# Patch embedding, latent attention and routed experts on one core: first patch tile normalised ahead of its transposes, attention scores handled in two pairs of banks

**Profiler page.** One profiled execution on the slowest core, in us unless ns is written; L12 is line 12 of the kernel. 1 busy time (PEld: TensorE's weight loads), 2 busy tenths in 40 slices (PEclk: granted clock), 3 DMA queues, 4 the chain that ended last, 5 costly groups with the idle time before them and its releaser, 6 DMA issues.

```text
span 423.6 us, 9195 instructions
## 1 busy us (share of the span) xinstructions
PE 392.6 (93%) x3677; PEld 341.1 (81%) x3677; DVE 243.8 (58%) x534; ACT 185.7 (44%) x311; POOL 153.6 (36%) x220
## 2 busy tenths in 40 slices
PE   3988998999998779989999999999999999999993
PEld 2876777777787667979999899989999999999982
DVE  4788777777767783445873255663434434444352
ACT  5334436757756545458533364232323223222230
POOL 3272214465254313655632142333323333233330
PEclk9999999999999999989999999999999999999998
DMA  7740000020221122133002112012221101122001
GB/s 204 227 148 24 13 3 23 7 77 3 76 77 34 46 76 49 44 96 99 23 22 47 24 43 68 24 23 49 37 66 31 44 24 43 25 66 46 22 1 44
DMA packets 14210, 22.21 MB, mean 52 GB/s; under 512 B 1887, under 2 KB 12331, under 8 KB 14040
## 3 DMA queue, kind: packets, MB, share of 16 engines
q1 hardware_dynamic: 14168, 21.63, 18.7%
HBM read 19.09 MB, written 1.93 MB: 50 GB/s over the span
## 4 chain that ended last, share of the span: by engine, by line
PE 72%; DVE 10%; ACT 6%; issue 3%; POOL 3%; DMA 2%; SPq 1%; POOLq 0%; DVEq 0%; ACTq 0%
PE ring L89 12%; PE ring L90 11%; PE ring L91 11%; PE proj_a L89 4%; PE proj_a L90 4%; PE proj_a L91 4%; ACT probs L764 4%; PE trans L89 3%; PE trans L91 3%; PE trans L90 3%; PE ring L1555 3%; PE psY L1568 2%; DMA praw<-in_patches 2%; DVE mx L1075 2%; PE ring L1525 2%
## 5 line engine op out<-in xcount | busy, mean ns | idle before, releaser
L657 POOL TENSOR_TENSOR hf<-sg,wu 128x456 f32<-128x456 f32 x64 | 74.6, 1171 | 147.4 <-DVE wu L1297 107.2
L89 PE MATMUL ring<-x2h,expert_w_hi 128*128 128x456 f32 x252 | 93.1, 369 | 0.0
L90 PE MATMUL ring<-x2h,expert_w_lo 128*128 128x456 f32 x252 | 92.8, 368 | 0.0
L91 PE MATMUL ring<-x2l,expert_w_hi 128*128 128x456 f32 x252 | 92.3, 366 | 0.0
L1297 DVE TENSOR_TENSOR wu<-ring,wb 128x456 f32<-128x456 f32 x63 | 39.4, 631 | 83.8 <-PE ring L91 77.3
L880 ACT ACTIVATE sg<-ring 128x456 f32<-128x456 f32 x63 | 34.6, 551 | 108.6 <-PE ring L91 108.6
L1304 DVE TENSOR_TENSOR hl<-hf,hh 128x456 fp32r<-128x456 f32 x64 | 53.4, 839 | 28.1 <-ACT hh L887 26.0
L887 ACT CAST hh<-hf 128x456 fp32r<-128x456 f32 x64 | 36.2, 572 | 37.5 <-POOL hf L657 37.3
L89 PEld LDWEIGHTS ring<-x2h,expert_w_hi 128*128 128x128 f32 x252 | 47.3, 188 | 4.8
L91 PEld LDWEIGHTS ring<-x2l,expert_w_hi 128*128 128x128 f32 x252 | 47.3, 188 | 4.8
L90 PEld LDWEIGHTS ring<-x2h,expert_w_lo 128*128 128x128 f32 x252 | 47.3, 188 | 4.4
(11 more groups left out here) (255 smaller groups left out, 700.9 us busy)
## 6 DMA issues: line engine op xcount, KB each, us to landing
wb<-routing_rows SPq DMA_DIRECT2D x32, 228.0 KB, 3.1
stage<-in_expert_weights SPq DMA_DIRECT2D x8, 768.0 KB, 4.3
out_tokens<-res SPq DMA_DIRECT2D x8, 228.0 KB
praw<-in_patches SPq DMA_DIRECT2D x5, 324.0 KB
h<-in_txt SPq DMA_DIRECT2D x2, 616.0 KB
raw<-in_attn_weights SPq DMA_DIRECT2D x1, 1024.0 KB, 13.3
wproj<-in_W_proj SPq DMA_DIRECT2D x1, 768.0 KB, 6.8
h<-emb SPq DMA_DIRECT2D x16, 36.0 KB
```

What stands on the lines that cost most here:

```text
L89: pe.matmul(out, whi, xhi, start=first, stop=False)
L90: pe.matmul(out, wlo, xhi, start=False, stop=False)
L91: return pe.matmul(out, whi, xlo, start=False, stop=last)
L657: pool.tensor_tensor(hf[m][:, :], sg[m][:, :], wu[m][:, :], ALU.mult).then_inc(hf_ready, 1)
```

**Old kernel.**

| what | before |
|---|---|
| time, median of 3 runs | 426.22 us (425.05 to 427.15) |
| profiled execution | 425.33 us, span 423.6 us |
| TensorE busy | 392.6 us (93%) |
| VectorE busy | 243.8 us (58%) |
| ScalarE busy | 185.7 us (44%) |
| GpSimd busy | 153.6 us (36%) |
| maximum over four banks (L1075) | 16 times, mean 2053 ns |
| exponential over four banks (L764) | 16 times, mean 1693 ns |
| granted TensorE clock, mean | 0.993 |

**Computes.**

```python
z = layernorm(patches, ln1_g, ln1_b) @ W_proj + b_proj      # 36 x 768 -> 36 x 256
h = concat([cls, layernorm(z, ln2_g, ln2_b)]) + pos_emb
h = concat([h, txt])                                         # 114 x 256 per image
x = layernorm(h)
c_kv = x @ W_dkv.T;  q = x @ W_dq.T @ W_uq.T                 # k_eff, v_eff from the weights
h = h + softmax(causal(q k_eff c_kv / sqrt(16))) c_kv v_eff
x = layernorm(h)
h = h + sum_e weights[e] * ((silu(x @ Wg[e]) * (x @ Wu[e])) @ Wd[e])
```

**Change tried.** The first tile is normalised in full before its transposes, and the weight and the bias of that norm come in with the copies out of PSUM; its product takes W_proj itself. The two rows come from one product series with two output rows, go to DRAM, and come back over 108 partitions. The order of the input DMAs and of the opening on all engines is another, and TensorE gets 16 extra transposes at the start. In the attention, scores, maxima and exponentials are handled in two pairs of banks: a first step computes the first pair of the next image's scores with the second pair of the last image's transposed scores, a second step the other way round; mdiag has two buffers. The splitting of expert weights on ScalarE and GpSimd is cut into thirds and starts at image 2.

```diff
-        whole = psum("ring", 2048)
-        ring = [whole[:, i * 1024:(i + 1) * 1024] for i in range(2)]
+        ring = [psum(f"ring{i}", 1024) for i in range(2)]
...
-        mdiag = sb(attention, "mdiag", [128, NB, T], F32R)
+        mdiag = [sb(attention, f"mdiag{b}", [128, NB, T], F32R) for b in range(2)]
...
+            patches_in(2)
             text(0)
-            patches_in(4)
             sp.wait_ge(cls_made, 1)
             sp.dma_start(h[0:1, :, :], cls[0:1, 2:3, :].to_broadcast([1, NI, C])).then_inc(cls_put, 16)
+            patches_in(3)
+            sp.wait_ge(crow_ready, 1)
+            sp.dma_start(rscratch, crow_row[0:2, :]).then_inc(crow_out, 16)
+            sp.wait_ge(crow_out, 16)
+            sp.dma_start(crow[:, :, :].rearrange("p a c -> p (a c)"), rscratch.rearrange("a c -> (a c)").partition_broadcast(TW)).then_inc(crow_in, 16)
...
+                if t == 0:
+                    for k in range(PT):
+                        at = (k // 3) * 512 + (k % 3) * w
+                        act.activation(pT[0][:, k * w:(k + 1) * w], ring[0][:, at:at + w], ACT.Identity,
+                                       scale=column[:, k:k + 1], bias=column[:, PT + k:PT + k + 1]).then_inc(pT_ready, 1)
...
-            act.wait_ge(mean_ready, 1)
-            act.activation(pn[:, :], praw[:, 0, :], ACT.Identity, bias=offset[0:TW, 0:1]).then_inc(pn_ready, 1)
+            act.wait_ge(first_scale, 1)
+            norm(pn[:, :], praw[:, 0, :], rstd, offset, P_COL[0]).then_inc(pn_ready, 1)
+            act.wait_ge(column_in, 16)
             patches_out(0)
-            act.wait_ge(column_in, 16)
             act.wait_ge(wproj_in, 16)
             for k in range(PT):
                 act.activation(wg[:, k, :], wproj[:, k, :], ACT.Identity, scale=column[:, k:k + 1]).then_inc(wg_ready, 1)
-            patches_out(1)
             act.wait_ge(blocks_ps, 1)
             act.copy(keys[:, :], trans[:, 0:T]).then_inc(blocks_ready, 1)
             act.copy(later[:, :], trans[:, T:2 * T]).then_inc(blocks_ready, 1)
+            patches_out(1)
+            act.wait_ge(crow_ps, 1)
+            act.copy(crow_row[0:2, :], psY[0:2, 0:C]).then_inc(crow_ready, 1)
+            embeddings_normalised(0)
...
-            def exponentials(n):
-                act.wait_ge(st_ps, n + 1)
+            def exponentials(n, a):
+                act.wait_ge(st_ps, 2 * n + a + 1)
                 after(act, pv_ps, n)
-                act.activation(probs[:, :, :], banks(), ACT.Exp).then_inc(exp_done, 1)
-
-            def weights_high(e):
+                act.activation(probs[:, 2 * a:2 * a + 2, :], pair(a), ACT.Exp).then_inc(exp_done, 1)
...
-                if t:
-                    dve.wait_ge(scales_ready, (1, 1, 3, 3, 5)[t - 1])
-                    dve.wait_ge(crow_ready, 1)
+                if t == 0:
+                    dve.wait_ge(rows_in, 16)
+                    dve.wait_ge(emb_ps, 1)
+                    dve.tensor_tensor(z[0:w, 0, :], embed_bank(0), rows[0:w, 0, :], ALU.add).then_inc(z_ready, 1)
+                    return
+                if t > 0:
+                    dve.wait_ge(scales_ready, (1, 1, 1, 5, 5)[t - 1])
                     dve.wait_ge(z_ready, t)
                     step.join()
...
-            step.join()
-            dve.tensor_scalar(offset[0:TW, 0:1], one_col(mv[0:TW, 0:1, 0:1]), -1.0, None, ALU.mult).then_inc(mean_ready, 1)
-            rsqrt(TW, slice(0, 1), mv, rstd, offset, nt, False)
+            rsqrt(TW, slice(0, 1), mv, rstd, offset, nt)
+            dve.sem_inc(first_scale, 1)
...
-            patch_moments(2)
-            seeds(0)
-            dve.wait_ge(brow_ps, 1)
-            dve.wait_ge(rows_in, 16)
-            step.then(dve.tensor_tensor(brow[:, :], psY[0:TW, 0:C], rows[:, 0, :], ALU.add))
             embedded(0)
             embedding_moments(0)
             norm_chain(Z_COL[0], Z_COL[0] + 1)
             dve.sem_inc(ln2_ready, 1)
+            patch_moments(2)
             patch_moments(3)
-            embedded(1)
-            embedding_moments(1)
-            seeds(1)
-            patch_moments(4)
-            seeds(2)
+            seeds(0)
+            dve.wait_ge(crow_in, 16)
+            step.then(dve.tensor_tensor(crow[:, 1, :], crow[:, 1, :], rows[:, 0, :], ALU.add))
             dve.wait_ge(text_in[0], 16)
             dve.wait_ge(cls_put, 16)
             tokens_in(0)
             token_moments(0, 3)
-            norm_chain(H_COL[0], Z_COL[1])
-            dve.sem_inc(ln2_ready, 1)
+            seeds(1)
+            embedded(1)
+            embedding_moments(1)
+            seeds(2)
...
-            def maximum(n):
+            def maximum(n, a):
                 after(dve, m_ps, n)
-                dve.wait_ge(s_ps, n + 1)
-                dve.tensor_reduce(by_strip(mx[:, :])[:, :, 0:NB], banks().rearrange("p b (j k) -> p b j k", j=NB),
-                                  AX.X, ALU.max).then_inc(max_done, 1)
+                dve.wait_ge(s_ps, 2 * n + a + 1)
+                dve.tensor_reduce(by_strip(mx[:, :])[:, 2 * a:2 * a + 2, 0:NB],
+                                  pair(a).rearrange("p b (j k) -> p b j k", j=NB), AX.X, ALU.max).then_inc(max_done, 1)
 
             def maxima_out(n):
                 dve.wait_ge(m_ps, n + 1)
-                after(dve, st_ps, n)
-                dve.tensor_tensor(mdiag[:, :, :], trans[:, 0:T].unsqueeze(1).to_broadcast([128, NB, T]),
+                after(dve, st_ps, 2 * n - 2)
+                dve.tensor_tensor(mdiag[n % 2][:, :, :], trans[:, 0:T].unsqueeze(1).to_broadcast([128, NB, T]),
...
-            def weight_row(ps, first, done):
+            def weight_rows():
 
                 pe.wait_ge(column_in, 16)
                 pe.wait_ge(wproj_in, 16)
                 for k in range(PT):
-                    last = pe.matmul(ps[0:TW, 0:C], column[:, first + k:first + k + 1].to_broadcast([128, TW]), wproj[:, k, :],
+                    last = pe.matmul(psY[0:2, 0:C], column[:, 0:2 * PT].rearrange("p (a k) -> p k a", a=2)[:, k, :], wproj[:, k, :],
                                      start=(k == 0), stop=(k == PT - 1))
-                last.then_inc(done, 1)
+                last.then_inc(crow_ps, 1)
...
+            warm(16)
             patch_transposes(0)
-            weight_row(psY, PT, brow_ps)
             embed(0)
+            weight_rows()
             patch_transposes(1)
-            weight_row(proj_b, 0, crow_ps)
+            key_weights()
             embed(1)
+            latent_weights()
             patch_transposes(2)
-            key_weights()
             embed(2)
...
+            def step_a(n):
+
+                if n + 1 < NI:
+                    keys_wait(n + 1)
+                    if n == 0:
+                        pe.wait_ge(max_done, 1)
+                    else:
+                        pe.wait_ge(exp_done, 2 * n - 1)
+                    block_masks(0)
+                if n > 0:
+                    pe.wait_ge(mdiag_ready, n)
+                    pe.wait_ge(max_done, 2 * n + 2)
+                    maxima_and_masks(n - 1, 1)
+                triangles((causal if n + 1 < NI else None, causal_t if n > 0 else None))
+                for j in range(NB):
+                    if j % 2 == 0 and n + 1 < NI:
+                        two_heads(n + 1, 0, j // 2)
+                    if n > 0:
+                        one_head(n - 1, 1, j)
...
+            def step_b(n):
+
+                pe.wait_ge(mdiag_ready, n + 1)
+                if n + 1 < NI:
+                    pe.wait_ge(max_done, 2 * n + 3)
+                else:
+                    pe.wait_ge(exp_done, 2 * n - 1)
+                maxima_and_masks(n, 0)
                 if n == 0:
+                    pe.wait_ge(max_done, 2)
                 else:
+                    pe.wait_ge(exp_done, 2 * n)
+                if n + 1 < NI:
+                    block_masks(1)
+                    triangles((causal_t, causal))
+                else:
+                    maxima_and_masks(n, 1)
+                    triangles((causal_t, causal_t))
+                for j in range(NB):
+                    one_head(n, 0, j)
+                    if n + 1 == NI:
+                        one_head(n, 1, j)
+                    elif j % 2 == 0:
+                        two_heads(n + 1, 1, j // 2)
...
+                step_a(n)
                 if n % 2 == 1:
                     p = (n + 3) // 2
                     if p < G:
+                        latents(p, (0,))
                 else:
+                    if n == 10:
+                        logits_back(0)
                     p = (n + 2) // 2
                     if p < G:
                         project_qk(p, 0)
+                    if p + 1 < G:
+                        tokens_transposed(p + 1)
+                    if p < G:
                         project_qk(p, 1)
                     if n == 14:
+                        pe.wait_ge(wh_ready, PIECES)
                         pe.wait_ge(wl_ready, PIECES)
```

(99 more changed lines are left out.)

459 lines of the change are left out of this document (208 added, 251 removed).

**After the run.** Slower: a run takes 4.6% more time than it did.

| what | before | after |
|---|---|---|
| time, median of 4 runs each, on one chip | 425.89 us (425.05 to 427.15) | 444.85 us (443.48 to 449.32) |
| ratio | | 1.046, 95% interval 1.038 to 1.054 |
| profiled execution, its span | 425.33 us, 423.6 us | 443.48 us, 441.8 us |
| TensorE busy | 392.6 us (93%) | 403.4 us (91%) |
| VectorE busy | 243.8 us (58%) | 239.5 us (54%) |

The kernel is slower by 19 us. One of the experiments, the fourth, has no ratio, because three of its four runs lay more than 1.5% above its fastest; its runs are given one by one.

The account below looks back on a forecast made before the run. Hand-overs between TensorE, VectorE and ScalarE were taken to bound the first 166 us, TensorE's expert work the rest. From 426.2 us, less 3 (opening), 6 (attention) and 3 (last images), came 414, put at 413 us, range 405 to 421.

Parts of the forecast that it names:

- Only the first 166 us can change: Whole kernel: hand-overs between engines hold it until about 166 us; behind that TensorE is nearly always busy with unchanged experts.
- Opening: the first transposes of tokens 3 to 4 us earlier, of which 3 stay: Opening: z of the first tile goes ahead of VectorE's wait for tile 2's moments; some 3 us gained.
- Attention in halves: 6 us back of 9.2 us of waits, in 16 images: Attention: TensorE works on one bank pair while the other is read; 6 of 9.2 us of waits come back.
- 3 us more from the last images: 140 to 160 us, last images: TensorE busy only 15.17 of 20 us; 3 us more gained there.
- Other side: VectorE overloaded by twice as many reductions, 433 us: Attention: extra reductions and semaphore steps cost 0.3 us for each of 16 images, opening loses 2; about 433 us; slower: 0.07.

Follow-up runs that it names:

- the fourth: Changed kernel with second expert's load early, tiles 3 and 4 in old order; added: tile 1 and moments of images 3 to 5 earlier. 434.61, 435.87, 434.86, 425.76 us.

**Why the prediction was wrong.**

Forecast were 413 us and a faster kernel; it took 444.85 us against 425.89, 4.6% slower. **The main cause is two new hand-overs in the first 104 us, none of them in the part of the attention that was redesigned.** One is the earlier start of the weight splitting, at image 2 instead of image 4: it makes ScalarE stand 7.29 us, at image 4, at the second expert's weights, which were not loaded yet, and TensorE 7.48 us behind it. With that one load put ahead of the last tile's put, and nothing else, the kernel took 437.19 us, 7.7 us less. The other is the opening, which became 10.0 us longer (the product with the values of image 0 starts at 65.26 instead of 55.28 us), since the first tile and the first images were served at the cost of the second tile, on VectorE above all, and TensorE lost its clock in the gaps. With the old order of tiles 3 and 4, tile 1 and tile 4 served earlier, and 37 extra transposes to hold the clock, added to the load put ahead, it took 428.69 us, another 8.5 us less, and 1.0064 times the kernel before (1.003 to 1.0099). These edits were tried as a group and in steps; how much each carries is less sure than their sum.

Step by step:

- **Only the first 166 us can change.** Right. The stretch from the product with the values of the last image to the end took 259.1 us before and 258.3 after.

- **Opening: the first transposes of tokens 3 to 4 us earlier, of which 3 stay.** The first half nearly held: they started at 29.60 instead of 32.42 us, 2.8 earlier. The second half failed. The step assumed that what tile 0 gains passes on to the first image's end. But image 0 has to wait for work that TensorE holds between its scores and its values, in the order of its queue, and part of that belongs to tile 1: the transposes of images 2 and 3 went from 42.30 to 48.31 us, as their xn came at 46.77 instead of 40.55. Two places in VectorE's order made it late. The z of tile 1 stands behind the moments of the first tokens, whose DMA VectorE waited for (2.19 us), and comes 2.8 us later; its embedding is put at 34.43 instead of 29.88 us. And the moments of images 3 to 5 stand behind the low part of the first latents, where VectorE was idle for 6.12 us, and come at 42.30 instead of 35.07 us. With tiles 3 and 4 in the old order, tile 1 first and these moments ahead of the latents, they came at 36.46 to 37.08 us in three kernels, and xn at 41.65 to 42.27. The lead of tile 0 was paid for by tile 1: in these three kernels the first xn came at 31.39 to 32.02 us (28.95 in the changed kernel, 31.77 before). The prediction did say that tiles 1 to 3 move around xn, and gave that no price. Instead of -3 us the opening brought +10.0.

- **The clock.** The prediction left it out; the profile before had a mean of 0.993. In the new order TensorE was busy 2.54 and 2.58 us of the 4 us windows from 36 and from 40 us on, and from 44 to 48 us the granted clock was 0.50, which is 1.2 of its 2.4 GHz; the product of six matmuls at 45.63 us took 2.90 us, against 1.46 us at clock 1.00. The Trainium skill, page "TensorE: Matmul & The Clock Gate", section "Part 1: The HAM clock gate", says that this clock moves between these two levels according to how busy the engine has been; the trace agrees in that the clock fell behind these thinner windows. But the clock by itself is the smaller part: with the load put ahead, the order left as it was and the clock held at 1.00 from 32 to 52 us by 53 extra transposes, the kernel took 436.38 us against 437.19, no difference that can be measured, and the product with the values of image 0 came at 66.87 us (66.76 without them). At 48.49 us that kernel was 1.4 us ahead, and it lost this again when its clock fell to 0.50 from 55 to 58 us. The clock counts for more once the data is no longer late: with tiles 1 and 4 served earlier, 37 extra transposes brought that product from 61.82 to 59.40 us, and the time from 431.28 to 428.69 us, with intervals that overlap slightly. Setting back the order of tiles 3 and 4 alone, with the load put ahead, brought some 3 us (434.12 us, overlapping too), with that product still at 64.84.

- **Attention in halves: 6 us back of 9.2 us of waits, in 16 images.** The rate came out: from image 4 to image 12 the loop gained 2.9 us in 8 images, 0.36 an image where 6/16 = 0.375 was forecast, and TensorE's waits there fell from 4.3 to 1.9 us. That it fits so closely is partly luck, as 2.8 of the 9.2 us stood in the last images, and no run has the two pairs of banks alone. From image 0 to 3 the gain was 0.2 us an image, and between image 3 and 4 stood the 7.5 us wait for the weights. That wait is the price that the prediction lacked. It said nothing of the weight splitting, though the change moves its start forward to image 2, and with it the first use of the second expert's weights from image 6 to image 4, and leaves their load behind a put that went only at 87.41 us.

- **3 us more from the last images.** Failed: from image 12 to image 15 the kernel took 22.25 us instead of 18.92, 3.3 us longer. At equal times TensorE looks fuller (19.52 us busy of 20 from 140 to 160, where before had 15.17), but other images run there. In the stretch with the last images, 160 to 180, it is busy 16.60 us at a clock of 0.88. The thin work of the last images was not filled; it moved. The step also counted the same waits twice: of the 3.2 us for maxima in the 9.2 us above, 2.8 us are two waits of the last images. These went but for 0.7 us, and waits for the exponentials of 2.3 us came in their place. The loss itself lies between images 14 and 15, 8.13 us instead of 4.63, and there the trace shows the clock: behind a wait of 1.03 us TensorE ran at 0.50, and five groups of the same instructions took 6.04 us together instead of 3.51; four transposes of 1.02 us more stand there. No run held the clock there, so this is read from the trace and not tried. In the kernel with the load put ahead, the opening in the order told above and 37 extra transposes in it, the stretch from image 12 to 15 stayed as long (21.88 us), again with a clock of 0.50, so the loss does not come from the opening.

- **Other side: VectorE overloaded by twice as many reductions, 433 us.** The side came true, by another way. Two halves of a maximum cost 2.21 us together against 2.05 (0.15 us more an image), but VectorE's sum fell from 243.8 to 239.5 us, and the steady loop became faster, not slower. The risk was looked for in VectorE's load in the loop, and lay in two places where a queue in its order held back work that was ready or needed sooner: VectorE's in the opening, and SyncE's between images 3 and 4.

The sum: +10.0 for the opening in place of -3; +9.2 between images 3 and 4 in place of nothing; -2.9 and -0.6 in the loop in place of -6; +3.3 for the last images in place of -3; -0.8 behind them. That gives +18.2 us in the profiled executions.

What stays open: the last 4 us of the opening, and a run that takes back the 3 us of the last images. Of the 4 us, in the kernel with all the edits above, 2.1 stand ahead of the transposes of images 2 and 3 (44.41 instead of 42.30 us). Behind them TensorE waits 1.05 us for z of tile 4 and does 1.2 us of the next latents ahead of the product with the values of image 0, which the kernel before does behind it. No run takes these apart.

**What to carry to other kernels.**

When a change moves the first use of some data forward, look up in the trace when that data lands, and which instruction its load stands behind in its queue: here a load whose buffer had been free since 79.57 us stood until 88.16 us behind a put that waited for the work of other engines. When one tile is put ahead, find the next point at which another tile is needed, and price what it loses; here that point, and not the first tile, set when the first image was done. And compare two traces by milestones of the algorithm, not by time windows: equal windows showed a gain at the end of the attention where there was a loss.

**What the runs showed that was not expected.**

The granted clock of the same program differs from run to run, and so does its time: the kernel with the load put ahead, tiles 3 and 4 set back and tile 1 served first took 425.76 us at a mean clock of 0.996 and 434.61 to 435.87 at 0.966 to 0.970; the one with tile 4 served earlier and 37 extra transposes besides took 425.42 and 425.57 us in its two runs at 0.997, and 428.26 to 430.51 us in the eight at 0.981 to 0.989. Both kernels in their best runs match the kernel before (medians of 425.90 and 425.62 us beside them). Where the extra transposes held the clock, the spread shrank too: with the load put ahead alone four runs lay between 433.59 and 440.07 us, and with 53 transposes added between 436.07 and 436.94.

Extra transposes whose result nobody reads held the granted clock: with 53 of them the windows from 32 to 52 us all read 1.00, where the changed kernel has 0.61, 1.00, 0.74, 0.50 and 0.91. They cost nothing that could be measured (436.38 us with them, 437.19 without), as they stood where TensorE was waiting, and in the time they gave nothing either, as what it waited for came no earlier.
